# Transposed scores by four heads, context by batch products, residual parts in PSUM, and the experts' product on GpSimd

### What does this kernel compute?

```python
# layer 0: x -> 16-head attention to ctx (scores + adj, masked), then experts
Q, K, V = heads(x_n, Wq, bq), heads(ctx, Wk, bk), heads(ctx, Wv, bv)   # 16 heads of 8
w = softmax(where(mask == 0, -inf, Q @ K.T / sqrt(8) + adj))
x = x + tanh(g_xattn[0]) * ((w @ V) @ Wo.T + bo)
h = silu(x_n @ gate_w[e]) * (x_n @ up_w[e])         # 16 experts of 32, and a shared part of 256
x = x + tanh(g_ffn[0]) * (shared_out + sum_e combine[e] * h[e] @ down_w[e])  # top 4 of 16
# layer 1: linear attention, 8 heads of 64
k, v = ctx @ Wkv                     # softmax of k over tokens, with a null row
context = k.T @ v                    # 64 x 64 for each batch and head
x = x + tanh(g_xattn[1]) * layer_norm(softmax(ln(x_n @ Wq)) * 8 @ context) @ Wout
x = x + tanh(g_ffn[1]) * tanh(x_n @ W @ A1 @ A2 + bias)
```

### Which lines change?

1. `TG` goes from 2 to 4: TensorE does the adds and the transposed scores of four heads in a run, in four banks.
2. The layer-1 context is computed as (contextᵀ·k)ᵀ·Wv: `kctx` (a new step, from a new load of ctx with tokens on the partitions) replaces `v1`, and `ctx` no longer sums over two token tiles.
3. `ks` and `qs` leave the residual in its PSUM bank in place of SBUF buffers `kr`, `qr`.
4. The second element product of `hid` moves from VectorE to GpSimd. ScalarE copies the up half out of PSUM ahead of it, and three buffers of th, sil and up take the place of four of th and sil.
5. The first normalisation `xn0` moves from VectorE to ScalarE; the zeroing `msr` from GpSimd to ScalarE.
6. Several loads are cut in pieces with semaphores of their own, two restacking DMAs are issued by ScalarE, and the step lists of all engines are new.

```diff
-HR = 4
-SG, TG = 2, 2
+HR = 3
+SG, TG = 2, 4
...
+        ctx_tok = v1[:, 0:2, :].rearrange("p k (t e) -> p (k t) e", e=E)
+        kctx = v1[:, 2:4, :]
...
-        th, sil = (spent[:, (HC + 4 * k) * S:(HC + 4 * k + 4) * S]... for k in range(2))
+        th, sil, up = (spent[:, (HC + 3 * k) * S:(HC + 3 * k + 3) * S]... for k in range(3))
...
         def hid_at(b, n):
-            return drained_at("gu", b, n)
+            return done_at("hid", b, n)
...
         # GpSimd
+            def hid_(b, n):
+                r = (b * HC + n) % HR
+                pool.wait_ge(*done_at("th", b, n))
+                if n == 0 and b:
+                    pool.wait_ge(*filled_at("down", b - 1))
+                pool.wait_ge(*drained_at("gu", b, n))
+                end(nc.gpsimd.tensor_tensor(hid[:, GU[n], :], sil[:, r, :], up[:, r, :], ALU.mult), "hid")
...
         # ScalarE
+            def msr():
+                act.wait_ge(*done_at("msz"))
+                rest = qst[:, :, :].bitcast(F32)[:, :, S // 2:N // 2]
+                end(nc.scalar.copy(rest, zero_col[:, :].unsqueeze(2).to_broadcast([P, SLOTS, (N - S) // 2])), "msr")
...
+            def xn0(n):
+                act.wait_ge(*done_at("pw", 0, n))
+                loaded(act, f"x{n}")
+                for t in range(chunk_tiles(n).start, chunk_tiles(n).stop):
+                    last = nc.scalar.activation(xn[:, t, :], x[:, t, :], ACT.Identity, bias=shift[:, t:t + 1], scale=rstd[:, t:t + 1])
+                end(last, "xn0")
...
-            def v1e(u):
-                evac(v1[:, u, :], bank_of("v1", u)[:, :], "v1", u)
+            def kc(b):
+                if b >= 2:
+                    act.wait_ge(*filled_at("ctx", b - 2))
+                evac(kctx[:, b % 2, :], bank_of("kctx", b)[:, :], "kctx", b)
...
                 end(nc.scalar.activation(th[:, r, :], gu[:, 0:S], ACT.Tanh, scale=0.5), "th")
+                end(nc.scalar.copy(up[:, r, :], gu[:, S:2 * S]), "up")
...
         # VectorE
-                drain(nc.vector.scalar_tensor_tensor(kr[:, cols], bank_of("kproj", n)[:, 0:cols.stop - cols.start], bk_col,
-                                                     kparts[:, 0, cols], ALU.add, ALU.subtract), "kproj", n)
-                dve.wait_ge(*drained_at("kproj", n))
-                end(nc.vector.tensor_copy(kparts[:, 1, cols], kr[:, cols]), "ks1")
+                bank = bank_of("kproj", n)[:, 0:cols.stop - cols.start]
+                link(nc.vector.scalar_tensor_tensor(bank, bank, bk_col, kparts[:, 0, cols], ALU.add, ALU.subtract))
+                end(nc.vector.tensor_copy(kparts[:, 1, cols], bank), "ks1")
                 dve.wait_ge(*done_at("ks1", n))
-                end(nc.vector.tensor_tensor(kparts[:, 2, cols], kr[:, cols], kparts[:, 1, cols], ALU.subtract), "ks2")
+                drain(nc.vector.tensor_tensor(kparts[:, 2, cols], bank, kparts[:, 1, cols], ALU.subtract), "kproj", n)
...
-            def hid_(b, n):
+            def sg(b, n):
...
-                link(nc.vector.scalar_tensor_tensor(sil[:, r, :], th[:, r, :], 1.0, gu[:, 0:S], ALU.add, ALU.mult))
-                drain(nc.vector.tensor_tensor(hid[:, GU[n], :], sil[:, r, :], gu[:, S:2 * S], ALU.mult), "gu", b, n)
+                ins = nc.vector.scalar_tensor_tensor(sil[:, r, :], th[:, r, :], 1.0, bank_of("gu", b, n)[:, 0:S], ALU.add, ALU.mult)
+                drain(ins, "gu", b, n)
+                dve.wait_ge(*drained_at("gu", b, n))
...
         # TensorE
+            def kctx_(b):
+                loaded(pe, f"ct{b // 2}")
...
+                bank = take_bank(pe, "kctx", b)
                 for k in range(C):
-                    pe.wait_ge(*drained_at("v1", b * C + k))
+                    t = b * C + k
+                    last = mm(bank[:, :], ctx_tok[:, t, :], kEn[:, t, :], start=(k == 0), stop=(k == C - 1))
+                fill(last, "kctx", b)
+
+            def ctx_(b):
...
                 for c in range(PR):
-                    for k in range(C):
-                        t = b * C + k
-                        for par in range(2):
-                            of_head = slice(c * P + D1 * par, c * P + D1 * (par + 1))
-                            last = mm(bank[D1 * par:D1 * (par + 1), c * D1:(c + 1) * D1], kEn[:, t, of_head],
-                                      v1[:, t, of_head], start=(k == 0), stop=(k == C - 1))
+                    for par in range(2):
+                        of_head = slice(c * P + D1 * par, c * P + D1 * (par + 1))
+                        last = mm(bank[D1 * par:D1 * (par + 1), c * D1:(c + 1) * D1], kctx[:, b % 2, of_head],
+                                  w1kv[:, I1 + of_head.start:I1 + of_head.stop], start=True, stop=True)
```

More of the change, by code:

```diff
@@ L79 @@
-proj.1@5 ob.2.1@7 etp.2.0@4 oa.2.1@1 etp.3.1@0 oa.2.0@2 ob.2.0@3 etp.3.0@6 oa.3.1@4 ob.3.1@5 ntp.2.1@0 tp.3.1@1
-ob.3.0@7 oa.3.0@6 ntp.2.0@0 ffn.1@1 proj.2@2 ntp.3.1@3 ntp.3.0@0 proj.3@1 tp.3.2@4 ffn.2@5 tp.3.3@6 ffn.3@7
+kproj.0@0 kproj.1@1 k1.0@2 tp.0.0@3 qproj.0@4 k1.4@5 k1.6@6 k1.2@7 ktp.0@0 k1.3@1 kproj.2@3 k1.1@2 tp.0.1@4 vproj.1@0
+qproj.1@4 vproj.0@2 ktp.1@3 k1.5@7 ktp.2@0 k1.7@2 tp.0.2@4 ktp.3@1 S.0@3 S.1@0 ktp.4@5 S.2@3 S.3@1 S.4@0 S.5@7 S.6@3
+S.7@5 ktp.5@1 qproj.2@4 S.8@0 S.9@7 S.10@6 S.11@3 ktp.6@1 mtp.0@5 S.12@2 S.13@0 ktp.7@1 kctx.1@7 kctx.0@5 kctx.2@1
@@ new lines @@
+kctx.3@6 S.14@7 S.15@4 ctx.1@3 ctx.0@2 S.16@5 S.17@0 ctx.3@7 ctx.2@6 T.0@1 T.1@3 T.2@2 T.3@7 S.18@6 S.19@4 mtp.1@5
+S.20@1 S.21@0 S.22@3 S.23@6 T.4@2 T.5@5 T.6@4 T.7@7 S.24@1 S.25@0 V.0@3 S.26@6 S.27@2 fa12@1 mtp.2@5 S.28@4 S.29@0
+S.30@3 S.31@7 V.1@6 T.8@1 T.9@5 T.10@2 T.11@4 S.32@0 S.33@6 S.34@3 S.35@7 wmean@1 w3@5 mtp.3@0 S.36@2 S.37@6 S.38@4
+S.39@3 V.2@7 T.12@5 T.13@0 T.14@1 T.15@2 S.40@7 S.41@6 S.42@4 S.43@3 mtp.4@5 S.44@7 S.45@0 wqt@5 S.46@6 S.47@1 V.3@4
+T.16@2 T.17@3 T.18@5 T.19@7 S.48@0 S.49@4 otp.0.0@6 gram0@1 otp.0.1@2 mtp.5@0 T.20@3 T.21@5 T.22@4 T.23@7 S.50@1
@@ new lines @@
+S.51@0 S.52@2 S.53@6 V.4@3 T.24@1 T.25@5 T.26@4 T.27@0 S.54@7 S.55@2 atp.0@3 V.5@6 T.28@1 T.29@7 T.30@5 T.31@3 S.56@2
+S.57@4 V.6@0 T.32@6 T.33@1 T.34@2 T.35@7 S.58@5 S.59@4 aproj.0@3 mtp.6@0 V.7@6 T.36@5 T.37@1 T.38@2 T.39@4 S.60@0
+S.61@7 V.8@6 T.40@3 T.41@5 T.42@0 T.43@1 S.62@2 S.63@7 V.9@4 tp.1.0@3 otp.1.1@2 mtp.7@5 otp.1.0@0 gu.0.0@7 logit.0@1
+gu.0.1@3 gu.0.2@5 gu.0.3@6 gu.0.4@4 gu.0.5@0 atp.1@2 V.10@1 T.44@7 T.45@3 T.46@5 T.47@6 aproj.1@2 T.48@1 T.49@4 T.50@0
+T.51@7 wtp.0@3 V.11@5 T.52@6 T.53@2 T.54@1 T.55@4 otp.2.0@3 comb.0.1@0 tp.1.1@5 otp.2.1@7 comb.0.0@6 V.12@2 T.56@0
@@ new lines @@
+T.57@1 T.58@5 T.59@4 gu.1.0@3 logit.1@7 gu.1.1@6 atp.2@2 down.0@0 gu.1.2@1 gu.1.3@5 gu.1.4@7 gu.1.5@3 aproj.2@4 V.13@2
+tp.2.0@6 V.14@0 T.60@1 T.61@2 T.62@4 T.63@6 gram.0@5 q.0.0@7 q.0.1@3 wtp.1@0 V.15@1 comb.1.1@2 comb.1.0@5 tp.1.2@4
+otp.3.0@6 otp.3.1@0 logit.2@7 gu.2.0@1 etp.0.0@4 atp.3@3 etp.0.1@5 down.1@7 aproj.3@0 oa.0.1@6 ob.0.1@2 ob.0.0@3
+oa.0.0@4 gu.2.1@5 gu.2.2@1 gu.2.3@2 ntp.0.1@6 gu.2.4@0 gu.2.5@5 wtp.2@1 tp.1.3@6 comb.2.1@3 comb.2.0@4 ntp.0.0@1
+logit.3@2 gu.3.0@6 gu.3.1@7 proj.0@1 tp.2.1@4 gu.3.2@2 down.2@0 q.1.1@5 q.1.0@4 tp.3.0@3 gu.3.3@1 gu.3.4@6 gu.3.5@7
@@ L81 @@
+wtp.3@2 ffn.0@3 gram.1@0 tp.2.2@1 comb.3.0@6 comb.3.1@7 q.2.0@3 gram.2@0 down.3@2 q.2.1@1 etp.1.1@6 etp.1.0@7 ob.1.1@5
+oa.1.1@4 oa.1.0@0 ob.1.0@2 tp.2.3@6 etp.2.1@7 gram.3@1 ntp.1.1@3 oa.2.1@6 ob.2.1@4 q.3.1@5 ntp.1.0@7 etp.2.0@3 q.3.0@0
+proj.1@2 ob.2.0@1 ntp.2.1@7 oa.2.0@3 etp.3.1@4 etp.3.0@6 oa.3.1@5 ob.3.1@0 ntp.2.0@7 oa.3.0@2 ob.3.0@4 proj.2@6
+ntp.3.1@1 tp.3.1@3 ntp.3.0@7 ffn.1@0 proj.3@5 tp.3.2@2 ffn.2@4 tp.3.3@1 ffn.3@3
 """
 DVE_ORDER = """
-msq st.0 ks.0 xn0.0 st.1 ks.1 kmax.0 qs.0 st.2 kmax.6 kmax.2 xn0.1 kmax.4 thalf mx.0 mx.1 mx.2 qs.1 ks.2 kmax.1 mx.3
@@ L89 @@
[L89 to L92, removed]
+msq st.0 ks.0 ks.1 kmax.0 st.2 qs.0 thalf kmax.2 kmax.6 kmax.4 st.1 kmax.3 kmax.1 ks.2 vb.1 vb.0 qs.1 kmax.5 kmax.7
+mx.0 kz mx.1 mx.2 mx.3 mx.4 mx.5 mx.6 mx.7 mx.8 mx.9 kfin mx.10 qs.2 mx.11 mx.12 mx.13 mx.14 ctxt.1 ctxt.0 ctxt.3
@@ new lines @@
+ctxt.2 mx.15 mx.16 mx.17 mx.18 mx.19 mx.20 mx.21 mx.22 mx.23 mx.24 mx.25 mx.26 mx.27 mx.28 mx.29 mx.30 mx.31 wqm mx.32
+mx.33 mx.34 mx.35 bw mx.36 mx.37 mx.38 mx.39 mx.40 mx.41 mx.42 mx.43 mx.44 mx.45 mx.46 mx.47 mx.48 mx.49 norm.0 mx.50
+mx.51 mx.52 mx.53 mx.54 mx.55 mx.56 mx.57 mx.58 mx.59 x1.0 mx.60 mx.61 mx.62 mx.63 norm.1 sg.0.0 rg.0 sg.0.1 sg.0.2
+sg.0.3 re.0 sg.0.4 sg.0.5 x1.1 cm.0.1 norm.2 cm.0.0 sg.1.0 rg.1 sg.1.1 x2.0 sg.1.2 re.1 x1.2 sg.1.3 sg.1.4 sg.1.5
+qvar.0 z.0.0 z.0.1 cm.1.0 norm.3 cm.1.1 rg.2 sg.2.0 re.2 on.0.1 x1.3 sg.2.1 sg.2.2 on.0.0 sg.2.3 x2.1 cm.2.0 sg.2.4
@@ L108 @@
-fh.3
+ldx.0 ldcols.0 ldid.0 warm ldx.1 kh.0 ldx.2 kh.1 ldrows.0 xn0.0 xT.0.0 qh.0 kexp.0 tg kEn.0 qst.0.1 qst.0.2 msr xn0.1
+kh.2 xT.0.1 kexp.1 qh.1 kexp.2 xn0.2 kexp.3 kEn.1 kEn.2 kexp.4 kEn.3 kexp.5 kEn.4 ek0 xT.0.2 kexp.6 kEn.5 kexp.7 kEn.6
+mrow.0 qh.2 kEn.7 kc.1 kc.0 kc.3 kc.2 exp.0 exp.1 exp.2 mrow.1 exp.3 exp.4 exp.5 exp.6 ev.0 exp.7 fa12e mrow.2 ev.1
```

(94 more changed lines are left out.)

107 lines of the change are left out of this document (38 added, 69 removed).

### Where does the old version spend its time?

One profiled execution on the slowest core, in us unless ns is written; L12 is line 12 of the kernel. 1 busy time (PEld: TensorE's weight loads), 2 busy tenths in 40 slices (PEclk: granted clock), 3 DMA queues, 4 the chain that ended last, 5 costly groups with the idle time before them and its releaser, 6 DMA issues.

```text
span 211.9 us, 5096 instructions
## 1 busy us (share of the span) xinstructions
PE 179.8 (85%) x1592; PEld 115.3 (54%) x1592; DVE 169.7 (80%) x670; ACT 105.0 (50%) x257; POOL 90.8 (43%) x141
## 2 busy tenths in 40 slices
PE   2193978999895798899999999999999997989843
PEld 0151424557342653375444766746779866678721
DVE  3979996999827699979985399888797899999730
ACT  3041247674673048574478384286362523747241
POOL 4749999605975881001002211362034307573330
PEclk9998599999999999999999999999999999999975
DMA  5816865954892000000000000000000000000001
GB/s 132 278 45 171 255 183 133 146 120 113 223 346 77 1 1 5 1 29 0 3 4 3 0 3 0 2 3 0 0 5 0 2 3 0 0 26 3 2 25 50
DMA packets 11806, 12.67 MB, mean 60 GB/s; under 512 B 1844, under 2 KB 9348, under 8 KB 11652
## 3 DMA queue, kind: packets, MB, share of 16 engines
q1 hardware_dynamic: 10916, 11.59, 20.8%
q10 hardware_dynamic: 864, 0.76, 1.2%
HBM read 7.33 MB, written 0.52 MB: 37 GB/s over the span
## 4 chain that ended last, share of the span: by engine, by line
DVE 35%; PE 33%; issue 16%; POOL 9%; DMA 3%; ACT 2%; SPq 1%; DVEq 0%; POOLq 0%; ACTq 0%
DVE unread L986 8%; PE bank L1187 5%; PE bank L1320 4%; DMA ctxT<-in_ctxT 3%; PE bank L1343 3%; DVE kEn L1084 3%; PE bank L1216 3%; PE bank L1405 3%; DVE on L1148 3%; DVE ostat L1153 2%; PE bank L1290 2%; PE bank L1378 2%; DVE v L1130 2%; POOL ctx_bd L628 2%; PE bank L1379 2%
## 5 line engine op out<-in xcount | busy, mean ns | idle before, releaser
L986 DVE CUSTOM_DVE_ANT_0 unread<-bank,adjm 128x256 bf16<-128x256 f32 x128 | 45.2, 418 | 4.6 <-PE bank L1285 4.6
L777 ACT ACTIVATE et<-bank 128x512 f32<-128x512 f32 x64 | 33.6, 597 | 9.6 <-PE bank L1290 9.4
L1320 PE MATMUL bank<-adds,identb 128*32 128x512 bf16 x256 | 19.7, 384 | 2.2 <-DVE mx L986 1.4
L515 POOL TENSOR_SCALAR vare<-mv 128x2 f32<-128x2 f32 (+1 forms) x15 | 3.6, 243 | 34.1 <-DVE mv L872 34.0
L1343 PE MATMUL bank<-et,vaug 128*32 128x256 f32 x256 | 16.1, 383 | 0.0
L729 ACT ACTIVATE xn<-x,shift,rstd 128x128 f32<-128x128 f32 x24 | 10.5, 485 | 8.7 <-POOL shift L520 8.7
L1378 PE MATMUL bank<-xnT,w_gate 128*128 128x256 f32 x48 | 14.7, 388 | 0.0
L1379 PE MATMUL bank<-xnT,w_up 128*128 128x256 f32 x48 | 14.3, 379 | 0.0
L817 ACT ACTIVATE kEn<-bank 128x256 f32<-128x256 f32 x24 | 9.0, 381 | 9.7 <-PE bank L1379 8.0
L653 POOL CAST wparts<-wts 128x32 bf16<-128x32 f32 x4 | 0.8, 209 | 29.2 <-DVE wts L1062 29.2
L1187 PE MATMUL bank<-ident,xn 128*128 128x128 f32 x32 | 7.0, 311 | 6.7 <-issue 3.6
(11 more groups left out here) (192 smaller groups left out, 449.4 us busy)
## 6 DMA issues: line engine op xcount, KB each, us to landing
mask<-in_mask SPq DMA_DIRECT2D x4, 256.0 KB, 6.1
maskT<-in_maskT SPq DMA_DIRECT2D x4, 256.0 KB, 5.7
l_in<-in_l SPq DMA_DIRECT2D x1, 1024.0 KB, 9.4
kst<-kparts SPq DMA_DIRECT2D x12, 64.0 KB, 2.6
qst<-qparts SPq DMA_DIRECT2D x12, 64.0 KB, 2.1
kst<-kparts SPq DMA_DIRECT2D x6, 128.0 KB, 3.0
adds<-adjparts SPq DMA_DIRECT2D x6, 128.0 KB, 3.6
qst<-qparts SPq DMA_DIRECT2D x6, 128.0 KB, 2.5
```

The source lines that it names most:

```text
L777: drain(nc.scalar.activation(et[:, j % (2 * SH), :, :].rearrange("p c s -> p (c s)"), bank_of("T", j)[:, :], ACT.Exp), "T", j)
L986: last = nc.vector.tensor_tensor_reduce(out=unread[:, i % 2, qc, :], in0=bank[:, qc * S:(qc + 1) * S], in1=adjm[:, b % 2, qc, :], scale=1. ...
L1320: mm(bank_of("T", k)[32 * r:32 * r + 32, :], identb[:, P:P + 32], adds[:, b % 2, r, :], start=True, stop=False)
```

### How fast was the old version?

| what | value |
|---|---|
| median of 3 runs | 212.36 us (210.36 to 212.58) |
| profiled execution: own time / span | 213.7 us / 211.9 us |
| mean granted TensorE clock | 0.965 of full |
| TensorE matmul busy | 179.8 us (85%) |
| VectorE busy | 169.7 us (80%) |
| ScalarE busy | 105.0 us (50%) |
| GpSimd busy | 90.8 us (43%) |
| chain that ended last | DVE 35%, PE 33%, issue 16%, POOL 9%, DMA 3% |

### Faster or slower?

New time over old: 0.964, so faster.

The changed kernel takes 204.06 us (median of 4 runs, 202.9 to 205.55) against 212.47 us: 8.4 us less, a ratio of 0.964 with an interval of 0.959 to 0.969. Its profiled execution took 202.9 us, with a span of 201.0 us.

What follows compares the result with a forecast made beforehand. The prediction took TensorE to bound the middle of the kernel, with VectorE close behind. From 212.4 us it took 6 us for TensorE's work and 2 us for VectorE's relief: 204.5 us, range 197 to 212 us.

Steps and rivals of the forecast that it cites:

- TensorE's work: Mostly mid-kernel: fewer change-overs between adds and scores, 3.7 us, and context products from 4.6 to 2.3 us; together 6 us.
- VectorE's relief: At the start and in the layer-1 tail: 2 us from VectorE losing the second element product and first normalisation.
- nearly all where TensorE sets the pace: The 6 us saved on TensorE were said to lie almost entirely in stretches that TensorE bounds.
- The rival that did not come: Experts' hidden product as fourth hop: 24 waits of about 0.4 us behind GpSimd, 10 us, 216 us; slower by over 1% 0.09.

### Why the time was right and half of the reasons were not

The time, 204.5 us forecast and 204.06 measured, came out by luck: the errors cancelled. The forecast gave 8 us to the named parts of the change, 6 of them TensorE's work and 2 VectorE's relief, and nothing to the new order of the steps. The main cause is in two halves. With all four named parts undone and only the new step lists, the loads and the small moves to ScalarE kept, the kernel took 208.25 us: about 4.1 of the 8.4 us are theirs (by the ratio of the runs 3.6 us, by its interval 1.2 to 5.9). The parts together bring the other 4.2 us.

**Missed: the new lists.** The forecast summed operations and gave the order of the steps no price; it took TensorE for idle only at the start. But from 51 to 91 us TensorE stood 6.2 of 40 us in the kernel before; with the new lists and the old parts it stood 3.2 us in the first 40 us from the first adds of the transposed scores on. From there to the last gate product the traced executions need 117.5 us before, 113.7 us with the new lists and the old parts, and 111.9 us in the changed kernel. Not all of that difference is the lists': in another execution with the old lists up to there, that of the kernel before with only the element product moved to GpSimd, a weight load landed 3.3 us sooner, TensorE stood 0.8 in place of 3.8 us behind GpSimd's preparation, and the stretch took 115.0 us. Loading the weights in whole pieces cost the changed kernel 1.0 us, which is within the noise, so it is mainly the order, or the small moves to ScalarE, which no run undid, and hardly the cut loads. Which steps of it is open: in the kernel before, preparing the weights earlier took away the stand of 3.8 us behind GpSimd and put one of 3.8 us behind a transfer in its place (ratio 1.012), and putting the weight steps later cost 3.2%. Neither tells more than that one step moved by itself did not help.

**Mis-sized: four heads in a run.** Forecast 3.7 us, from fewer change-overs of TensorE between the adds and the scores; undone, it cost 1.1 us, which the runs can hardly tell from nothing. The work did fall by about 0.23 us a run, sixteen times, as forecast. But a run of four needs four free banks, and TensorE stood 3.5 us before its adds, mostly for VectorE's drains, where with pairs it stood for none; from the first adds to the last gate product it was idle 6.7 us with four heads in a run and 4.3 with pairs. The step that failed is "nearly all where TensorE sets the pace": where VectorE drains the banks just in time, a shorter TensorE waits longer. That changing the tiling mode drains the array is a key property in the Trainium skill's page "TensorEngine Tiling (Array Packing)" (section Key Properties); the traces agree, with 0.23 us for each run that was joined.

**Near in size, the place not shown: VectorE's relief.** Forecast 2 us from it, at the start and at the end, with the rest hidden behind TensorE. With the element product put back on VectorE the changed kernel took 207.66 us, 3.6 us more by the medians and 2.5 by the ratios, which the noise can hardly tell from 2. In its trace the stretch from the first adds to the last gate product is 2.6 us longer, 2.1 of them TensorE's busy time over the same products, with the clock at 0.83 between 150 and 160 us; whether VectorE brought that is open. That most of the 10.1 us stays hidden was right. The move to GpSimd alone did nothing for the kernel before: from the first to the last gate product it took 77.2 us with the product on either engine, and the time rose 1.9%. That the relief pays only under lists that let VectorE use it is likely by these two runs, and not shown.

**Near in size, the reason not shown: the context.** Forecast 2.3 us, from the halved small products. They did halve, but ahead of the first adds, where TensorE is busy only 35.9 of 48.6 us and does not set the pace alone. Put back, the old form took 207.64 us, 3.6 us more by the medians and 2.9 by the ratios. In its trace the first adds came 3.2 us later; with the other parts undone too they came 1.0 us later, and two executions with the same steps up to there differ by 1.5. The larger products cost the same in both forms, as forecast: 0.60 us each at the full clock. The forecast left out the four evacuations that fall away, and how much each of these counts is open.

**Not priced: the residual in PSUM.** The forecast gave it nothing, since no operation goes. It was undone only together with the other parts, so no run shows its price.

**The rival that did not come.** The added hop to GpSimd was to cost 10 us. The product took 0.74 us there (17.3 us for all 24), more than the 0.62 assumed; GpSimd had the room, and the others waited for it 0.2 us in all. In the kernel before, with the products badly placed in GpSimd's list, a part of this rival did come: ScalarE stood behind them, TensorE 2.0 us behind ScalarE, and the time was 216.57 us.

The parts' prices seem not to add: 1.1, 3.6 and 3.6 us alone and 4.2 us together by the medians, 0.7, 2.5, 2.9 and 4.0 by the ratios. With some 2 us of doubt on each, that is not shown.

### What carries over to other kernels?

Price a change of order like a change of work: here it made about half of the gain, and no sum of durations shows it. A saving on the engine that is full can come back as a wait if it asks for more buffers at once, as 2.4 us did here; look at what drains them before counting it. Where a wait is to be taken away, ask what the same engine waits for next, since two waits of 2.5 and 1.3 us gave nothing when they were removed alone; and look for the wait in a second execution first, since in another one only 0.8 of these 3.8 us was there.

### What was not expected of the hardware?

A short stand can cost more than its length, through TensorE's clock, but need not. In the kernel before with the product on GpSimd, TensorE stood 2.0 us at 166 us, and from 170 to 176 us it ran at the lower of its two levels, 1.2 GHz (granted 0.50):

```profile
160.00:167.00 7.00, 6.41 (x35) 5.39 (x34) 6.01 (x31) 3.13 (x9) 3.55 (x10) 1.00 0.01 2
167.00:174.00 7.00, 5.61 (x15) 2.69 (x16) 1.86 (x4) 2.40 (x8) 3.61 (x6) 0.69 0.01 2
170.00:176.00 6.00, 6.00 (x16) 2.81 (x16) 2.62 (x7) 0.19 (x1) 1.05 (x2) 0.50 0.00 0
174.00:181.00 7.00, 6.93 (x46) 5.62 (x45) 5.48 (x23) 2.62 (x6) 3.30 (x7) 0.82 0.00 0
```

In the kernel before, a stand of 2.5 us from 66 us on, with TensorE busy 1.5 of 4 us, left the clock at 1.00, and it was 1.00 up to 91 us:

```profile
66.00:70.00 4.00, 1.51 (x16) 1.47 (x14) 1.78 (x8) 0.37 (x1) 3.62 (x6) 1.00 0.06 16
```

What made the difference is open.

The granted clock of whole executions ran from 0.94 to 0.99, lowest (0.944 to 0.955) in the kernel with the weight steps late, which was also the slowest. The page "TensorE: Matmul & The Clock Gate" of the Trainium skill (Part 1: The HAM clock gate) says that the default is the throttled level and that activity releases it; the fall after the stand of 2.0 us agrees, and the stand of 2.5 us shows that not every one brings it.
